# Local attention with pre-scaled queries, negated maxima and regrouped score and value products

### Which function is being tuned?

```python
WINDOW, HEADS, DIM_HEAD, QK_SCALE = 64, 8, 64, 8.0

def l2norm(t):
    return t / jnp.clip(jnp.linalg.norm(t, axis=-1, keepdims=True), 1e-12)

def rotate_half(x):
    x1, x2 = jnp.split(x, 2, axis=-1)
    return jnp.concatenate([-x2, x1], axis=-1)

def _layer(x, wqkv, qs, ksc, wo, lg, lb, w1, b1, w2, b2):
    h = shift_token(x)
    q, k, v = jnp.split(h @ wqkv, 3, axis=-1)         # then 8 heads of 64
    q = l2norm(q) * qs
    k = l2norm(k) * ksc
    q, k = rotary_xpos(q, k)                          # q*cos*scale + rotate_half(q)*sin*scale; k likewise, / scale
    # local attention: each window of 64 queries sees its own and the previous window of keys
    sim = jnp.einsum('bhwid,bhwjd->bhwij', bq * QK_SCALE, look_around(bk))
    attn = jax.nn.softmax(jnp.where(mask, -big, sim), axis=-1)
    o = jnp.einsum('bhwij,bhwjd->bhwid', attn, look_around(bv))
    x = x + o @ wo
    h = layernorm(shift_token(x)) * lg + lb
    a, g = jnp.split(h @ w1 + b1, 2, axis=-1)
    return x + (a * gelu(g)) @ w2 + b2
```

### What does the change do?

Queries are multiplied by their inverse norm on GpSimd, like the keys (`scale(m, 0)` and `scale(m, 1)`), and the factor 8 goes into the query rows of the rotary table once. The exponential then has no `scale`, the factors `rq8` and `nrq8` and the multiplication behind each maximum fall away, and the maximum is written negated. The second rotary product, two instructions on half heads, is one instruction that reads the halves in swapped order. GpSimd's copy of x falls away (TensorE reads the stream itself), and its copy of half windows of values becomes two DMA transfers. TensorE's turn of queries and keys now waits for the scaled queries. TensorE's four score groups stand in two adjacent pairs, the two value groups side by side, and the normed transpose ahead of the first pair.

```diff
+            def window_values(m):                       # SyncE's queue; GpSimd's copies of the same name fall away
+                s = m % 2
+                sp_.wait_ge(f_v[1], m + 1)
+                if later(m * 2 - 2):
+                    sp_.wait_ge(f_z, m * 2 - 2)
+                sp_.dma_start(vmid[s][0:WIN, :], v1[s][0:WIN, 1, :]).then_inc(f_vm[s], 16)
+                sp_.wait_ge(f_v[0], m + 1)
+                sp_.dma_start(vmid[s][WIN:P, :], v1[s][WIN:P, 0, :]).then_inc(f_vm[s], 16)
...
             def inverse_norm(m, j):
                 if not live(m):
                     return
                 pool.wait_ge(f_ss, m * 2 + 2 - j)
-                if j == 0 and later(m):
-                    pool.wait_ge(f_rq8, m)
                 o = rqk[:, :, j * H1:(j + 1) * H1]
-                pool.tensor_tensor(o, ss[:, :, j * H1:(j + 1) * H1], half, ALU.pow).then_inc((f_rq, f_rk)[j], 1)
-
-            def scale_keys(m):
-                if not live(m):
-                    return
+                pool.tensor_tensor(o, ss[:, :, j * H1:(j + 1) * H1], half, ALU.pow)
                 pool.drain()
+
+            def scale(m, j):
+                if not live(m):
+                    return
                 for t in range(TB):
-                    kk = qk[m % 2][t][:, INNER:].rearrange("p (h k) -> p h k", h=H1)
-                    last = pool.tensor_tensor(kk, kk, rqk[:, t, H1:].unsqueeze(2).to_broadcast([P, H1, DH]), ALU.mult)
-                last.then_inc(f_kn, 1)
+                    y = qk[m % 2][t][:, j * INNER:(j + 1) * INNER].rearrange("p (h k) -> p h k", h=H1)
+                    last = pool.tensor_tensor(y, y, rqk[:, t, j * H1:(j + 1) * H1].unsqueeze(2).to_broadcast([P, H1, DH]),
+                                              ALU.mult)
+                last.then_inc((f_qn, f_kn)[j], 1)
...
             def step(n):                                # GpSimd
                 add_rot(n - 1, 2)
                 inverse_norm(n - 1, 1)
                 normalise1(n - 2, 1)
                 add_rot(n - 1, 3)
-                scale_keys(n - 1)
+                inverse_norm(n - 1, 0)
                 normalise1(n - 2, 3)
+                scale(n - 1, 1)
+                scale(n - 1, 0)
                 ln_rstd(n - 3)
                 for e in ENDS_AFTER.get(n - 1, ()):
                     end_rstd1(e)
                 add_rot(n, 0)
-                inverse_norm(n - 1, 0)
                 add_rot(n, 1)
-                window_values(n - 2)
-                copy_x(n + 2)
...
                         last = act.activation(p1[a][:, h, t, :], bank(SCORES[a][h])[:, t * P:(t + 1) * P], ACT.Exp,
-                                              bias=nb1[a][:, h, t:t + 1],
-                                              scale=rq8[m % 2][:, t, 2 * a + h:2 * a + h + 1],
-                                              accum_out=sm1[a][:, h, t:t + 1])
+                                              bias=nb1[a][:, h, t:t + 1], accum_out=sm1[a][:, h, t:t + 1])
...
                     pe.wait_ge(f_kn, m + 1)             # TensorE, turn_qk
-                    pe.wait_ge(f_add, m * 4 + 4)
+                    pe.wait_ge(f_qn, m + 1)
...
                 project1(n, 3)                          # TensorE, step(n)
+                turn_normed(n - 3)
                 scores1(n - 1, 1)
-                turn_normed(n - 3)
                 scores1(n - 1, 0)
                 ffn_out(n - 4)
                 project1(n + 1, 0)
                 values1(n - 2, 0)
+                values1(n - 2, 1)
                 scores1(n - 1, 3)
-                values1(n - 2, 1)
+                scores1(n - 1, 2)
                 project1(n + 1, 1)
-                scores1(n - 1, 2)
                 attn_out(n - 2)
...
                 dve.tensor_tensor(o1, src, ca, ALU.mult)
-                dve.tensor_tensor(o2[:, :, 0:32], src[:, :, 32:64], cb[:, :, 0:32], ALU.mult)
-                dve.tensor_tensor(o2[:, :, 32:64], src[:, :, 0:32], cb[:, :, 32:64], ALU.mult).then_inc(f_rot, 1)
+                halves = lambda v: v.rearrange("p h (s k) -> p h s k", s=2)
+                dve.tensor_tensor(halves(o2), halves(src)[:, :, ::-1, :], halves(cb), ALU.mult).then_inc(f_rot, 1)
...
-                dve.tensor_scalar(rq8[m % 2][:], rqk[:, :, 0:H1], 8.0, None, ALU.mult)
-                dve.tensor_scalar(nrq8[m % 2][:], rqk[:, :, 0:H1], -8.0, None, ALU.mult).then_inc(f_rq8, 1)
...
                 dve.wait_ge(f_s, m * 4 + RANK[a] + 1)
-                dve.tensor_reduce(mx1[a][:], scores_both(a).rearrange("p h (t n) -> p h t n", t=TB), AX.X, ALU.max)
-                dve.drain()
-                dve.tensor_tensor(nb1[a][:], mx1[a][:], nrq8[m % 2][:, :, 2 * a:2 * a + 2].rearrange("p t h -> p h t"),
-                                  ALU.mult).then_inc(f_nb, 1)
+                if later(m):
+                    dve.wait_ge(f_e, m * 4 + RANK[a] - 3)
+                dve.tensor_reduce(nb1[a][:], scores_both(a).rearrange("p h (t n) -> p h t n", t=TB), AX.X, ALU.max,
+                                  negate=True).then_inc(f_nb, 1)
...
                 neg_max(n - 1, 3)                       # VectorE, step(n)
+                neg_max(n - 1, 2)
                 rotate(n + 1, 0)
-                neg_max(n - 1, 2)
```

More of the change, by code:

```diff
@@ L370, in build_program @@
         qk = [[qk_first, from_big(2 * INNER)], qk_odd]
-        xc = from_scratch(TB, D)
         hT = [from_scratch(S) for _ in range(3)]
@@ L377, in build_program @@
         rqk = from_scratch(TB, 2 * H1)
-        rq8 = two(from_scratch, TB, H1)
-        nrq8 = two(from_scratch, TB, H1)
-        mx1, nb1, sm1, rs1 = ([from_scratch(2, TB) for _ in range(PAIRS1)] for _ in range(4))
+        nb1, sm1, rs1 = ([from_scratch(2, TB) for _ in range(PAIRS1)] for _ in range(3))
         oT1 = two(from_scratch, PAIRS1, S)
@@ L387, in build_program @@
         UNITS = LAYERS * B
-        (f_xc, f_xT, f_hT, f_qk, f_sq, f_rot, f_add, f_ss, f_rk, f_kn, f_rq, f_rq8, f_tr, f_trs,
-         f_s, f_nb, f_e, f_p, f_r, f_pp, f_vm, f_t, f_pt0, f_pt1, f_z, f_zsb, f_wo, f_xm, f_sh, f_var, f_rstd, f_hn,
+        (f_xT, f_hT, f_qk, f_sq, f_rot, f_add, f_ss, f_kn, f_qn, f_tr, f_trs,
+         f_s, f_nb, f_e, f_p, f_r, f_pp, f_t, f_pt0, f_pt1, f_z, f_zsb, f_wo, f_xm, f_sh, f_var, f_rstd, f_hn,
          f_h2ps, f_h2, f_g, f_a, f_gl, f_hg, f_w2, f_x, f_wqk, f_wv, f_wwo, f_wf1, f_wf2) = (
              sem(f"f_{n}") for n in (
[2 rows of a table removed]
[2 rows of a table added]
                  "hn", "h2ps", "h2", "g", "a", "gl", "hg", "w2", "x", "wqk", "wv", "wwo", "wf1", "wf2"))
         f_vps, f_v = ([sem(f"f_{n}{t}") for t in range(TB)] for n in ("vps", "v"))
+        f_vm = [sem(f"f_vm{s}") for s in range(2)]
         layer_in = sem("layer_in")
@@ L622, in _ @@
             put(TILES - 1, 1)
+            def window_values(m):
[6 more added lines that the diff above has]
+                sp_.dma_start(vmid[s][WIN:P, :], v1[s][WIN:P, 0, :]).then_inc(f_vm[s], 16)
+            sp_.wait_ge(f_x, B)
+            for m in range(UNITS):
+                window_values(m)
             outc = out.rearrange("b (t p) d -> p (b t) d", p=P)
@@ L809, in _ @@
             half = mhalf[:].rearrange("p (t h) -> p t h", t=TB)
-            def copy_x(m):
-                if not live(m):
-                    return
[L814 to L818, removed]
             def add_rot(m, i):
@@ L833, in inverse_norm @@
                 pool.wait_ge(f_ss, m * 2 + 2 - j)
-                if j == 0 and later(m):
-                    pool.wait_ge(f_rq8, m)
                 o = rqk[:, :, j * H1:(j + 1) * H1]
-                pool.tensor_tensor(o, ss[:, :, j * H1:(j + 1) * H1], half, ALU.pow).then_inc((f_rq, f_rk)[j], 1)
-            def scale_keys(m):
+                pool.tensor_tensor(o, ss[:, :, j * H1:(j + 1) * H1], half, ALU.pow)
+                pool.drain()
+            def scale(m, j):
                 if not live(m):
                     return
-                pool.drain()
                 for t in range(TB):
-                    kk = qk[m % 2][t][:, INNER:].rearrange("p (h k) -> p h k", h=H1)
-                    last = pool.tensor_tensor(kk, kk, rqk[:, t, H1:].unsqueeze(2).to_broadcast([P, H1, DH]), ALU.mult)
-                last.then_inc(f_kn, 1)
+                    y = qk[m % 2][t][:, j * INNER:(j + 1) * INNER].rearrange("p (h k) -> p h k", h=H1)
+                    last = pool.tensor_tensor(y, y, rqk[:, t, j * H1:(j + 1) * H1].unsqueeze(2).to_broadcast([P, H1, DH]),
+                                              ALU.mult)
+                last.then_inc((f_qn, f_kn)[j], 1)
             def ln_rstd(m):
@@ L859, in normalise1 @@
                                    ALU.mult).then_inc(f_pp, 1)
[L861 to L872, removed]
             def step(n):
@@ L899, in _ @@
             run_batches(batch, 5)
-            copy_x(0)
+            apart(pool)
             batch(6)
@@ L904, in _ @@
             add_rot(0, 1)
-            copy_x(1)
             batch(8)
             batch(9)
```

(14 more changed lines are left out.)

### What did one profiled run look like?

The page is one execution under the profiler, slowest core; times in us unless marked ns, Lnnn a source line. Parts: engine busy times, 40 slices in busy tenths (PEclk is TensorE's granted clock), DMA queues, the critical chain, the costliest instruction groups (busy, mean ns, idle before and its releaser), DMA issues. The chain is left out here.

```text
span 859.6 us, 23912 instructions
## 1 busy us (share of the span) xinstructions
PE 718.1 (84%) x7870; PEld 530.1 (62%) x7870; DVE 678.0 (79%) x2051; ACT 583.8 (68%) x1750; POOL 522.1 (61%) x602
## 2 busy tenths in 40 slices
PE   5999999999989852994556568999999999999775
PEld 3666666666659741984434335566666666667564
DVE  5788888888876755553575779999999999999775
ACT  3688888888860011674242356899999999999771
POOL 4745555555542674333882388888888888888621
PEclk9999999999999865998597878999999999999999
DMA  8464444444410093332110000000000000000001
GB/s 217 139 220 171 172 168 171 169 167 167 168 57 2 29 292 121 100 111 73 44 40 1 0 1 2 2 2 2 2 2 2 3 2 2 2 2 2 2 15 36
DMA packets 62020, 61.86 MB, mean 72 GB/s; under 512 B 13275, under 2 KB 50766, under 8 KB 61774
## 3 DMA queue, kind: packets, MB, share of 16 engines
q1 hardware_dynamic: 59854, 56.17, 19.9%
q0 software_dynamic: 2048, 4.20, 1.6%
HBM read 17.55 MB, written 23.00 MB: 47 GB/s over the span
## 5 line engine op out<-in xcount | busy, mean ns | idle before, releaser
L701 POOL TENSOR_TENSOR scratch<-scratch 128x256 f32<-128x256 f32 (+1 forms) x128 | 105.7, 826 | 109.2 <-DVE scratch L1773 109.2
L1096 ACT ACTIVATE scratch<-psum,scratch 128x128 f32<-128x128 f32 x256 | 114.6, 477 | 9.0 <-DVE scratch L2123 8.8
L948 ACT ACTIVATE scratch<-psum,scratch 128x256 f32<-128x256 f32 x256 | 117.5, 479 | 3.6 <-DVE scratch L1791 3.6
L837 POOL TENSOR_TENSOR scratch<-scratch,mhalf 128x16 f32<-128x16 f32 x32 | 93.5, 2922 | 0.0
L827 POOL TENSOR_TENSOR big<-big 128x512 f32<-128x512 f32 x64 | 81.7, 1276 | 10.4 <-DVE big L2097 9.9
L1224 PE MATMUL psum<-scratch 128*64 128x256 f32 x480 | 62.1, 379 | 0.9 <-DMA scratch<-xT 0.9
L1784 DVE TENSOR_TENSOR psum<-psum,causal 128x512 f32<-128x512 f32 x64 | 44.8, 699 | 20.4 <-PE psum L1248 20.1
L1248 PE MATMUL psum<-scratch 64*128 64x128 f32 (+1 forms) x512 | 59.2, 350 | 0.0
L1274 PE MATMUL psum<-scratch 128*64 128x256 f32 (+1 forms) x512 | 55.8, 338 | 2.2 <-DVE scratch L1779 2.2
L1096 ACT ACTIVATION_READ_ACCUMULATOR scratch<-psum,scratch 128x1 f32 x256 | 57.3, 224 | 0.0
L948 ACT ACTIVATION_READ_ACCUMULATOR scratch<-psum,scratch 128x1 f32 x256 | 54.7, 213 | 0.0
(11 more groups left out here) (290 smaller groups left out, 2183.4 us busy)
## 6 DMA issues: line engine op xcount, KB each, us to landing
routed_in<-zfill SPq DMA_DIRECT2D x64, 256.0 KB, 2.2
scratch<-w_qkv SPq DMA_DIRECT2D x60, 193.0 KB, 2.2
scratch<-xT SPq DMA_DIRECT2D x60, 128.0 KB, 2.1
scratch<-routed_in SPq DMA_DIRECT2D x47, 64.0 KB, 1.8
routed_out<-scratch SPq DMA_DIRECT2D x23, 128.0 KB, 1.9
big<-in_L_ffn_W SPq DMA_DIRECT2D x1, 2048.0 KB, 8.4
stream<-in_L_attn_resid_pre SPq DMA_DIRECT2D x4, 256.0 KB, 3.5
big<-in_L_ffn_b SPq DMA_DIRECT2D x1, 1024.0 KB, 12.2
```

The source lines that it names most:

```text
L701: pool.tensor_tensor(y, y, rs[s][:, t, :].unsqueeze(2).to_broadcast([P, 2, n]), ALU.mult).then_inc(b_p, 1)
L837: pool.tensor_tensor(o, ss[:, :, j * H1:(j + 1) * H1], half, ALU.pow).then_inc((f_rq, f_rk)[j], 1)
L948: last = act.activation(pr[s][:, t, h, :], scores_of(s)[:, h, t * S:(t + 1) * S], ACT.Exp, bias=nb[s][:, 2 * t + h:2 * t + h + 1], accum_o ...
L1096: last = act.activation(p1[a][:, h, t, :], bank(SCORES[a][h])[:, t * P:(t + 1) * P], ACT.Exp, bias=nb1[a][:, h, t:t + 1], scale=rq8[m % 2] ...
```

### How long did it take before?

| what | before |
|---|---|
| median of three runs | 860.31 us |
| profiled execution, span | 859.6 us |
| mean granted TensorE clock | 0.932 |
| busy TensorE (PE) | 718.1 us (84%) |
| busy VectorE (DVE) | 678.0 us (79%) |
| busy ScalarE (ACT) | 583.8 us (68%) |
| busy GpSimd (POOL) | 522.1 us (61%) |
| instructions | 23912 |

### Did it help?

Change in run time: +4.5%.

| | before | after |
|---|---|---|
| median | 859.91 us (4 runs) | 898.66 us (4 runs) |
| ratio to before | 1 | 1.0452, 95% interval 1.0431 to 1.0472 |
| profiled execution, span | 859.6 us | 896.7 us |
| mean granted TensorE clock | 0.932 | 0.906 |
| busy PE / DVE / ACT / POOL | 718.1 / 678.0 / 583.8 / 522.1 us | 725.2 / 659.5 / 561.7 / 535.0 us |

A forecast was written before the change was run, and what follows sets the result against it. Three engines were taken as nearly full, with ScalarE's 19.5 us per step the next floor; 16 x 0.65 = 10 us plus 2 us for pipeline filling and emptying gave 860 - 12 = 848 us, 838 to 858 us 8 times in 10.

The forecast's parts named there:

- TensorE should lose part of its 0.6 us idle, a step of 20.1 to 20.3 us.: TensorE, per step: same work, less idle and some tenths at group changes; step 0.6 to 0.7 us under 20.86 us.
- The 2 us that the forecast added for the filling and emptying of the pipeline: Pipeline fill and empty, where latency counts: 2 us more gain, beyond 10 us from 16 full steps.
- The way to slower, 867 us.: GpSimd's fixed order delays queries' turn and layer norm's power, setting a 21.3 us step; slower by over 0.3%: chance 0.13.
- The term: Extra time per full step if GpSimd sets the step: 16 x 0.45 us more, giving 867 us.
- VectorE loses some 3.5 us.: VectorE, per step: 2.6 us of multiplications, 0.55 us from one swapped product, plus two small query factors; well off the limit.
- The four products behind the maxima: VectorE, per step: four multiplications behind the maxima fall away, 4 x 0.65 = 2.6 us.
- ScalarE's 19.5 us is the next floor.: ScalarE, per full step: its 19.5 us of work, 93% busy, becomes the next limit once VectorE is lighter.
- The regrouping removes three changes of groups.: TensorE, per step: three fewer changes between score, value and projection groups, saving part of some tenths of a us.

### Why was the prediction wrong?

**The main cause.** In each step of the pipeline GpSimd raises a variance of the layer norm to the power -1/2, and VectorE uses that to form the normed rows in four products, two of them from SBUF (the row products). Before, this power was called behind one normalising product, with 2.24 us of waiting to spare. The change put 4.5 us of key and query scalings between the two. The power came 2.3 us after its variance, the normed rows came after it, and TensorE, whose turn (transposes) of queries and keys reuses the PSUM bank that those rows are read from, stood still for 2.43 us in nearly every step. With the power moved ahead of the query scaling, and nothing else touched, the ratio to the kernel before fell from 1.0452 to 1.0050. With the power moved late in the kernel before, and nothing else of the change, it rose to 1.0353.

**The sum of a step.** Before, a step took 20.86 us, 0.26 of it in that wait:

```profile
643.78 1.22 PE L1527 MATMUL psum<-ident,big 64*128 64x64 f32 x32 [0.26 <-DVE scratch L2184]
```

After, the usual step took 23.66 us. From the first of the layer norm's 16 powers to the last the kernel took 341.3 us in place of 307.0, so 34.3 of the 37.1 us that the span grew lie in the steps. The difference of 2.80 us per step is made of:
- 2.17 us more wait at the turn (2.43 - 0.26);
- 0.94 us from the clock. The granted clock was 0.50 (1.2 GHz) in the 2.1 us behind one such wait, and the turn took 1.97 in place of 1.22 us. Two steps with a mean clock of 0.99 took 22.7 us, the usual ones with 0.93 took 23.66, one with 0.87 took 24.94. When the clock falls is not settled by the length of this wait: after 2.4 us of it the clock did not fall each time; with the power moved up it stayed at 1.00 (1.55 us of wait); with the power late and TensorE's old order it fell in most steps (1.43 us of wait). With the power late in the kernel before, steps took 22.2 us at 1.00 and 23.7 us at 0.93, so there the clock cost 1.5 us;
- 0.58 us at the turn of probabilities, which spanned 1.79 us (656.27 to 658.06) in place of 1.21 with the power moved up: its second half waited 0.37 us, for a VectorE product that stands behind VectorE's normalising, and that normalising took 1.30 us beside the scalings, 0.69 us where they were not running;
- less 0.89 us of gain elsewhere (20.86 - 0.26 = 20.60 before, 21.26 - 1.55 = 19.71 with the power moved up).

**"TensorE should lose part of its 0.6 us idle, a step of 20.1 to 20.3 us."** So ran the forecast, 0.6 to 0.7 us less per step. Of such a gain 0.89 us per step shows when the wait at the turn is subtracted; whether a kernel without that wait would have it all, no run shows. The step of the argument that failed is that TensorE's idle would only shrink: it went by busy shares, and did not follow the new order on GpSimd to the power, the rows and the shared bank. With the power moved up and one wait that keeps GpSimd's sums off the row products, the step was 20.51 us, 0.35 less than before, and the ratio 0.9932: that is the gain forecast, in part. The 2 us that the forecast added for the filling and emptying of the pipeline did not show: the first of the 16 powers came at 539.1 us in place of 536.5.

**The way to slower, 867 us.** The forecast named it: query scalings ahead of the power that already waits 2.24 us. Slower was given a chance of 0.13, and this way was sized as GpSimd's own step, 18 us of work and 3 of waits, 21.3 us. GpSimd did not set the step; it waited too. The price came from the chain behind it: a stretched row product, a wait on a bank, a lower clock. The term was 0.45 us and measured 2.80.

**"VectorE loses some 3.5 us."** Over-sized. In the kernel with the power moved up and the added wait VectorE was busy for 17.7 us of a step of 20.51, against 20.05 us of one of 20.86 before: 2.3 us less. The instructions named did go, but the row products from SBUF, now beside GpSimd's scaling, rose from 0.31 to 0.60 us on average, two per step, and the rest of the gap is not traced. The four products behind the maxima, 0.65 us on average, were no work of that size: one that met no GpSimd product took 0.17 us, the others ended with the GpSimd product beside them.

**"ScalarE's 19.5 us is the next floor."** Wrong: without a `scale` operand an exponential took 404 ns in place of 478 in the stretch of 600 to 700 us, and in the kernel just named ScalarE was busy for 17.7 us of a step, 19.5 before.

**"The regrouping removes three changes of groups."** With the power moved up, it was worth 0.1 us per step outside the wait, and lengthened the wait by 0.5: the old order gave a ratio of 1.0011 and the new one 1.0050. The intervals overlap a little, so the sign is probable, not settled.

### What carries over to other kernels?

An operation that an in-order engine calls early for another unit is the first thing to check when work is put ahead of it: take its idle time as the slack (2.24 us here), set the work put ahead of it against that (4.5 us), and follow who waits for it, also through a reused PSUM bank. Where VectorE's products from SBUF lie on the path, place them beside a GpSimd instruction that does not hold them (here its power), or let GpSimd wait for them, as it did here for a gain of 1.2%. Busy shares near 100% name the candidates for a floor, not the slack of a chain.

### What did the hardware show that was not expected?

Two kinds of VectorE instruction whose data lie in SBUF waited for the GpSimd product that ran beside them: products of two SBUF operands (the normalising took 1.30 us in place of 0.69) and the row products, which have one (0.90 to 1.25 us in place of 0.30). The small ones so ended about when it ended. Not every read of SBUF was held: a sum from SBUF (L2073, 651.58 us in the kernel after) took its usual 0.68 us inside GpSimd's normalising of 651.43 to 652.47. The hold went the other way too: the scaling that began at 655.44 us, while VectorE's normalising ran to 656.03, took 1.49 us in place of 1.04. Beside GpSimd's power the row products were not held. The timeline of the kernel before shows one within a power of 2.92 us, and two of the four-element products behind the maxima, the second beside a sum (L827, 648.68 to 649.94 us):

```profile
642.63 2.92 POOL L837 TENSOR_TENSOR scratch<-scratch,mhalf 128x16 f32<-128x16 f32 x1
...
643.08 0.30 DVE L2184 TENSOR_SCALAR scratch<-scratch,mv,rstd 128x64 f32<-128x64 f32 x1
...
648.14 0.17 DVE L2123 TENSOR_TENSOR scratch<-scratch 128x4 f32<-128x4 f32 x1
648.68 1.26 POOL L827 TENSOR_TENSOR big<-big 128x512 f32<-128x512 f32 x1
648.99 0.97 DVE L2123 TENSOR_TENSOR scratch<-scratch 128x4 f32<-128x4 f32 x1
```

The Trainium skill, "SBUF — State Buffer", section "Who interferes with whom", says that a VectorE instruction with two inputs in SBUF contends with a GpSimd instruction that reads SBUF, that one in a mode that uses two ports contends with GpSimd, and that whoever issues first gets the shared port pair for the whole instruction. The sums and scalings here agree (a row product took 1.05 us beside a sum, 0.30 us with GpSimd idle); in which mode the row products ran no run here shows. The power does not agree, since a row product took 0.30 us in the middle of it.

Exponentials of 128x128 got shorter when their per-row `scale` fell away. Groups in 600 to 700 us, first of before, then of after:

```profile
L1096 ACT ACTIVATE scratch<-psum,scratch 128x128 f32<-128x128 f32 x79 | 35.5, 478 | 1.2 <-DVE scratch L2123 1.2
```

```profile
L1081 ACT ACTIVATE scratch<-psum,scratch 128x128 f32<-128x128 f32 x72 | 26.0, 404 | 0.4 <-DVE scratch L2099 0.4
```

Over the whole span the means are 477 and 386 ns. The Trainium skill, "ScalarE: Activation LUTs", section "What ACT_TABLE_LOAD costs", puts about 93 ns on each operand that is a per-partition pointer. The 91 ns between these means agree; in the stretch shown it is 74.
